# An inverted bottleneck expanded by quarters of the image instead of halves

## The diff under test

The expansion goes by quarters of 14 rows. Its units are (quarter, tile): four 128-channel tiles for each quarter, and the 64-channel tile once for each half, between its two quarters, 18 units of eight depthwise steps each. The padded planes become three of 16 rows in place of two of 30; a 128-channel unit has two chunks of matmuls, with two rows of overlap between neighbouring quarters. The depthwise results lie in two sets of a quarter, in turn, in the same space. Each quarter is projected in two chunks once its last unit is done, and the table has one run of steps, ages 2 to 77. The old values of three edge rows of x are kept, not one. A first tap waits for the projection two quarters back, and the 64-channel tile's for the one before. Further, many calls of the helper `wait`, which leaves out a wait for a constant of zero or less, are written as plain `wait_ge`; all of these have positive values.

```diff
+def part_rows(q):
+    top = max(QUART * q - 1, 0)
+    return top, min(QUART * q + QUART + 1, H) - top
...
-PARTS = [1 if u % KT == KT - 1 else 2 for u in range(2 * KT)]
-PART0 = [sum(PARTS[:u]) for u in range(2 * KT + 1)]
+UNITS = [(2 * s + b, k) for s in range(2) for b in range(2) for k in range(KT) if k < KT - 1 or b == 0]
+N_U = len(UNITS)
+U_OF = {x: h for h, x in enumerate(UNITS)}
+LAST_OF = [max(U_OF[a, k] for a, k in UNITS if a == q or (a == q - q % 2 and k == KT - 1)) for q in range(4)]
+HB = 3
+TILES = [x for x in UNITS if x[1] < KT - 1]
+
+def chunks(h):
+    return 4 if UNITS[h][1] == KT - 1 else 2
...
-    weight = [1.0] * (PART0[KT] * TAPS1)
-    bounds = ((2, MIDDLE), (MIDDLE + 6, TICKS - 6))
+    weight = [1.0] * (N_U * TAPS1)
+    first, end = 2, TICKS - 6
...
-    for u in range(2 * KT):
-        first = steps[TAPS1 * PART0[u]]
-        for c in range(4):
-            products.append((max(first - 6 + c, 0) if u else c // 2, "unit", u, c))
-        products.append((max(first - 2, 1), "tap", u, 0))
-        products.append((steps[TAPS1 * PART0[u + 1] - 1] + 1, "relu", u, 0))
-    for s in range(2):
-        for c in range(4):
-            products.append((steps[TAPS1 * PART0[KT * (s + 1)] - 1] + 2 + c, "project", s, c))
+    for h in range(N_U):
+        first = steps[TAPS1 * h]
+        for c in range(chunks(h)):
+            products.append((max(first - 2 - chunks(h) + c, 0) if h else c // 2, "unit", h, c))
+        products.append((max(first - 2, 1), "tap", h, 0))
+        products.append((steps[TAPS1 * h + TAPS1 - 1] + 1, "relu", h, 0))
+    for q in range(4):
+        for c in range(2):
+            products.append((steps[TAPS1 * LAST_OF[q] + TAPS1 - 1] + 2 + c, "project", q, c))
...
-        hbuf = sb("hbuf", [P, 2, 30, 58])
+        hbuf = sb("hbuf", [P, HB, QUART + 2, 58])
-        xedge = sb("xedge", [C, W])
+        xedge = sb("xedge", [C, 3, W])
...
-        def dwtile(k):
-            n = HALF * W if k < 4 else QUART * W
-            return dwo[:, k * HALF * W:k * HALF * W + n]
+        def dwtile(q, k):
+            n = QUART * W
+            at = (4 * (q % 2) + k) * n if k < 4 else 8 * n
+            return dwo[:, at:at + n]
...
             def product(ex, name, u, c):
...
-                    if s == 1 and c == 0:
-                        wait(pe, s_edge, ex.at(1, 1))
-                        pe.matmul(bank[:, 0:W], w1, xedge[:, :], start=True, stop=True)
-                        mm = pe.matmul(bank[:, W:rows * W], w1, xb[:, ex.par, HALF * W:(r + rows) * W], start=True, stop=True)
+                    if q > 0 and c == 0:
+                        pe.wait_ge(s_edge, ex.at(1, 1))
+                        pe.matmul(bank[:, 0:W], w1, xedge[:, q - 1, :], start=True, stop=True)
+                        mm = pe.matmul(bank[:, W:rows * W], w1, xb[:, ex.par, (r + 1) * W:(r + rows) * W], start=True, stop=True)
...
-                    wait(pe, s_relu, ex.at(2 * KT, KT * (u + 1)))
+                    pe.wait_ge(s_relu, ex.at(N_U, LAST_OF[u] + 1))
...
             def first_tap(ex, u):
...
-                wait(act, s_l0mm, ex.at(N_L0, L0_USE["project", 0, 3] + 1 if s else 0))
+                free = q - 2 if k < 4 else q - 1
+                wait(act, s_l0mm, ex.at(N_L0, L0_USE["project", free, 1] + 1 if free >= 0 else 0))
...
             def depthwise(ex, n):
...
-                dve.scalar_tensor_tensor(out=ends if tap == TAPS1 - 1 else acc, in0=hb[:, top:top + QUART, dx:dx + W],
+                dve.scalar_tensor_tensor(out=ends if tap == TAPS1 - 1 else acc, in0=hb[:, dy:dy + QUART, dx:dx + W],
...
             def residual(ex, s, c):
-                r = HALF * s + CH * c
+                r = QUART * s + CH * c
```

More of the change, by code:

```diff
@@ L187, in expand_schedule @@
         other[t + DVE_LAG] += {"rows_and_weights": 2.5, "corners": 0.4, "scale": 1.5, "cols0": 0.25, "cols1": 0.25, "pooled": 3.0}.get(name, 0)
-    weight = [1.0] * (PART0[KT] * TAPS1)
-    bounds = ((2, MIDDLE), (MIDDLE + 6, TICKS - 6))
+    weight = [1.0] * (N_U * TAPS1)
+    first, end = 2, TICKS - 6
     steps, products = [], []
[L191 to L202, removed]
-    for u in range(2 * KT):
-        first = steps[TAPS1 * PART0[u]]
-        for c in range(4):
-            products.append((max(first - 6 + c, 0) if u else c // 2, "unit", u, c))
-        products.append((max(first - 2, 1), "tap", u, 0))
-        products.append((steps[TAPS1 * PART0[u + 1] - 1] + 1, "relu", u, 0))
-    for s in range(2):
-        for c in range(4):
-            products.append((steps[TAPS1 * PART0[KT * (s + 1)] - 1] + 2 + c, "project", s, c))
+    span = [(START + age) % TICKS for age in range(first, end)]
+    level = (sum(weight) + sum(other[t] for t in span)) / len(span)
+    room = [max(level - other[t], 0.3) for t in span]
+    scale = sum(weight) / sum(room)
+    t, left = 0, room[0] * scale
+    for w in weight:
+        while left < w / 2 and t < len(span) - 1:
+            t += 1
+            left += room[t] * scale
+        steps.append(first + t)
+        left -= w
+    for h in range(N_U):
[7 more added lines that the diff above has]
+            products.append((steps[TAPS1 * LAST_OF[q] + TAPS1 - 1] + 2 + c, "project", q, c))
     return steps, sorted(products, key=lambda x: x[0])
@@ L217 @@
 N_DW = len(DW_TICK)
+CLEARS = [U_OF[TILES[len(TILES) - 4 + b - HB]] + 1 for b in range(HB)]
+N_PAD = HB + 2 + HB
+PADS = []
+for _u, (_q, _k) in enumerate(UNITS):
+    if _k == KT - 1:
+        PADS.append(HB + 1 + (_q > 0))
+    else:
+        PADS.append(min(_k, HB - 1) + 1 if _q == 0 else HB + 2 + _k % HB + 1 if _q == 3 else 0)
 L0_USE = {x: n for n, x in enumerate(x[1:] for x in PRODUCTS if x[1] in ("unit", "project"))}
@@ L468, in iteration @@
                         w = min(ZCH, FLAT - q * ZCH)
-                        wait(sp, s_zev, sa.at(NT, t + 1))
+                        sp.wait_ge(s_zev, sa.at(NT, t + 1))
                         k = sa.slot(NZ, q, 2)
@@ L499, in iteration @@
                             if name == "spatial":
-                                wait(sp, s_sa, at.at(1, 1))
+                                sp.wait_ge(s_sa, at.at(1, 1))
                                 sp.sem_inc(s_sturn, 1)
@@ L527, in iteration @@
                     if tick == START - 1 and old is not None:
-                        wait(sp, s_x1, old.at(8, 8))
+                        sp.wait_ge(s_x1, old.at(8, 8))
                         sp.sem_inc(s_sturn, 1)
@@ L640, in turn_rows @@
                 if f == 1 and j == 0:
-                    wait(pe, s_y, at.at(7, 7))
+                    pe.wait_ge(s_y, at.at(7, 7))
                 for a in range(4):
@@ L650, in dft_rows @@
                 n = F_USE[f"rows{f}", "dft", j]
-                wait(pe, s_fev, at.at(N_F, F_USE[f"rows{f}", "turn", j] + 1))
+                pe.wait_ge(s_fev, at.at(N_F, F_USE[f"rows{f}", "turn", j] + 1))
                 bank = f_bank(at, n)
@@ L661, in turn_cols @@
                 bank = f_bank(at, n)
-                wait(pe, s_fev, at.at(N_F, F_USE[f"rows{f}", "dft", 6] + 1))
+                pe.wait_ge(s_fev, at.at(N_F, F_USE[f"rows{f}", "dft", 6] + 1))
                 for a in range(min(4, KW - 4 * g)):
@@ L669, in dft_cols @@
                 n = F_USE[f"cols{f}", "dft", g]
-                wait(pe, s_fev, at.at(N_F, F_USE[f"cols{f}", "turn", g] + 1))
+                pe.wait_ge(s_fev, at.at(N_F, F_USE[f"cols{f}", "turn", g] + 1))
                 bank = f_bank(at, n)
@@ L708, in attend @@
                     if j == 0:
-                        wait(pe, s_xsq, at.at(1, 1))
+                        pe.wait_ge(s_xsq, at.at(1, 1))
                     rows = [HALF * j + CH * q for q in range(4)]
@@ L723, in attend @@
                     b = small(at, name)
-                    wait(pe, s_map, at.at(256, 256))
+                    pe.wait_ge(s_map, at.at(256, 256))
                     pe.sem_inc(s_eturn, 1)
@@ L743, in attend @@
                     b = small(at, name)
-                    wait(pe, s_pool, at.at(5, 5))
+                    pe.wait_ge(s_pool, at.at(5, 5))
                     for i in range(3):
@@ L762, in attend @@
                     if j == 0:
-                        wait(pe, s_fq, at.at(16, 16))
+                        pe.wait_ge(s_fq, at.at(16, 16))
                     for tap in range(TAPS):
@@ L771, in turn_samples @@
             def turn_samples(sa, n):
-                wait(pe, s_mul, sa.at(N_TH, n + 1))
+                pe.wait_ge(s_mul, sa.at(N_TH, n + 1))
                 wait(pe, s_stev, sa.at(N_TH, n))
@@ L789, in turn_z @@
             def turn_z(sa, t):
-                wait(pe, s_z, sa.at(NT, t + 1))
+                pe.wait_ge(s_z, sa.at(NT, t + 1))
                 pe.transpose(y_bank[0:C, P:2 * P], zt[:, sa.slot(NT, t, 2), :], ident[:, :]).then_inc(s_ztr, 1)
@@ L852, in evacuate @@
                     return
+                s = q // 2
+                r, rows = chunk_rows(s, c)
                 if c == 0:
```

(53 more changed lines are left out.)

121 lines of the change are left out of this document (62 added, 59 removed).

## The computation

```python
def _L0_conv_ref(x, w1, g1, b1, m1, v1, wdw, gdw, bdw, mdw, vdw, w2, g2, b2, m2, v2):
    h = jnp.einsum('oc,bchw->bohw', w1, x)           # 96 -> 576 channels
    h = jax.nn.relu(_bn(h, g1, b1, m1, v1))
    h = _dwconv3x3(h, wdw)                           # 3x3 depthwise, padding 1
    h = jax.nn.relu(_bn(h, gdw, bdw, mdw, vdw))
    out = jnp.einsum('oc,bchw->bohw', w2, h)         # 576 -> 96 channels
    out = _bn(out, g2, b2, m2, v2)
    return x + out
# _L1_conv_ref: two FFT magnitudes, channel and spatial attention, a 3x3 convolution for offsets
# and gate, 9-tap deformable sampling (bilinear), batch norm over all images, x + ..., relu
```

## Where the time went without the edit

| what | value |
|---|---|
| time, median of 3 | 12787.22 us (12744.6 to 12799.67) |
| profiled execution, time and span | 12773.24 us, 12770.6 us |
| PE busy (matmul) | 10381.5 us, 81% |
| PE busy (weight load, beside matmul) | 8134.1 us, 64% |
| DVE busy | 10462.8 us, 82% |
| ACT busy | 5245.8 us, 41% |
| POOL busy (gathers) | 8169.2 us, 64% |
| chain that ended last | PE 50%, DVE 22%, issue 9%, ACT 7%, DMA 6% |
| granted TensorE clock | 0.776 |

### Its profile

The page is one execution under the profiler, slowest core; times in us unless marked ns, Lnnn a source line. Parts: engine busy times, 40 slices in busy tenths (PEclk is TensorE's granted clock), DMA queues, the critical chain, the costliest instruction groups (busy, mean ns, idle before and its releaser), DMA issues.

```text
span 12770.6 us, 200690 instructions
## 1 busy us (share of the span) xinstructions
PE 10381.5 (81%) x59590; PEld 8134.1 (64%) x59590; DVE 10462.8 (82%) x23247; ACT 5245.8 (41%) x9929; POOL 8169.2 (64%) x7204
## 2 busy tenths in 40 slices
PE   4788888888888888888888888888888888888740
PEld 1566666767666676766666666666767666677630
DVE  6688888988888898888889888888988888887542
ACT  2444444444444444444444444444444444444212
POOL 0076666667666666766666676666667666767750
PEclk7787777778778778887778888777878777778755
DMA  0154444455454445554444554444455444445569
GB/s 19 42 162 144 146 145 134 145 149 159 144 149 148 135 146 150 162 147 145 144 134 146 152 164 147 142 145 132 145 150 159 145 147 143 138 143 159 170 186 294
DMA packets 642153, 1869.61 MB, mean 146 GB/s; under 512 B 148072, under 2 KB 258160, under 8 KB 622583
## 3 DMA queue, kind: packets, MB, share of 16 engines
q0 software_dynamic: 460800, 1416.04, 37.9%
q1 hardware_dynamic: 180220, 439.85, 11.2%
HBM read 1573.36 MB, written 280.77 MB: 145 GB/s over the span
## 4 chain that ended last, share of the span: by engine, by line
PE 50%; DVE 22%; issue 9%; ACT 7%; DMA 6%; POOL 3%; SPq 2%; DVEq 0%; ACTq 0%; POOLq 0%
PE bank L766 15%; DVE sums L1119 10%; PE bank L786 10%; PE bank L624 6%; DVE gbuf L1251 6%; PE bank L613 5%; PE bank L778 4%; POOL gbuf L580 3%; DMA xb<-x_scratch 2%; DMA corner_scratch<-cort 2%; PE bank L654 2%; PE bank L673 2%; PE bank L756 1%; PE bank L690 1%; ACT hbuf L849 1%
## 5 line engine op out<-in xcount | busy, mean ns | idle before, releaser
L580 POOL DMA_INDIRECT gbuf<-corner_scratch,rowi x7200 | 8169.0, 1135 | 4188.0 <-issue 1970.4
L1251 DVE SCALAR_TENSOR_TENSOR gbuf<-gbuf,wts 128x192 f32<-128x192 f32 (+1 forms) x14400 | 4417.4, 361 | 575.3 <-DMA gbuf<-corner_scratch,rowi 545.7
L1119 DVE SCALAR_TENSOR_TENSOR sums<-hbuf,wdw,sums 128x784 f32<-128x784 f32 x3072 | 3173.0, 1033 | 66.0 <-issue 34.2
L786 PE MATMUL bank<-wd,samp 97*128 97x96 f32 x14400 | 2256.9, 326 | 19.8 <-ACT zc L1012 19.8
L786 PEld LDWEIGHTS bank<-wd,samp 97*128 97x128 f32 x14400 | 2205.6, 242 | 40.6 <-ACT samp L1001 32.5
L766 PE MATMUL bank<-wc,aux 102*128 102x164 f32 x14400 | 2188.7, 308 | 0.2 <-DMA aux<-freq_scratch 0.2
L766 PEld LDWEIGHTS bank<-wc,aux 102*128 102x128 f32 x14400 | 2108.4, 195 | 89.0 <-issue 19.1
L1001 ACT ACTIVATE samp<-bank 96x384 f32<-96x384 f32 x2400 | 1160.8, 484 | 1723.8 <-PE bank L778 1703.3
L613 PE MATMUL bank<-xb,w1t 96*128 96x392 f32 (+1 forms) x2240 | 1423.5, 729 | 436.8 <-ACT hbuf L849 399.1
L778 PE MATMUL bank<-ident,gbuf 128*96 128x128 f32 x7200 | 1469.9, 322 | 233.2 <-ACT samp L1001 168.5
L778 PEld LDWEIGHTS bank<-ident,gbuf 128*96 128x96 f32 x7200 | 937.4, 147 | 735.6 <-issue 586.1
(11 more groups left out here) (149 smaller groups left out, 9604.9 us busy)
## 6 DMA issues: line engine op xcount, KB each, us to landing
corner_scratch<-cort SPq DMA_DIRECT2D x416, 384.0 KB
gbuf<-corner_scratch,rowi POOLq DMA_INDIRECT x7200
gbuf<-z_scratch SPq DMA_DIRECT2D x32, 1200.0 KB, 12.8
xb<-in_x SPq DMA_DIRECT2D x32, 1176.0 KB
x_scratch<-xb SPq DMA_DIRECT2D x32, 1176.0 KB, 6.2
abuf<-sa_scratch SPq DMA_DIRECT2D x32, 1176.0 KB
xb<-x_scratch SPq DMA_DIRECT2D x32, 1176.0 KB, 16.5
out<-dwo SPq DMA_DIRECT2D x32, 1176.0 KB, 8.2
```

The lines of the kernel that those rows point to most:

```text
L580: pool.indirect_dma_start(out=gbuf[:, k, 4 * a:4 * a + 4, :].rearrange("p a c -> p (a c)"), out_offset=None, in_=corner_d[sa.par], in_offs ...
L786: mm = pe.matmul(y_bank[:, 0:C], samp[:, k, tap, :], wd[:, tap, :], start=(tap == 0), stop=(tap == TAPS - 1))
L1119: dve.scalar_tensor_tensor(out=ends if tap == TAPS1 - 1 else acc, in0=hb[:, top:top + QUART, dx:dx + W], scalar=wdw[:, k, tap + 1:tap + 2] ...
L1251: ins = dve.scalar_tensor_tensor(out=to, in0=step, scalar=wts[:, sa.par, t, THIRD * th + a, axis:axis + 1], in1=to, op0=ALU.mult, op1=ALU.add)
```

## Forecast, written ahead of the run

DVE and PE, both busy over 80%, were taken to bound the kernel in turns. Per image 7 + 2 - 1.3 - 0.5, about 7 us of some 372, gave 235 us over 33 images: 12550 us, range 12320 to 12800.

## Timing with the edit

New time over old: 1.0218, so slower.

The changed kernel took 13043.22 us (13038.42 to 13056.25); the kernel before took 12765.91 us beside it. The ratio is 1.0218, with a 95% interval of 1.0187 to 1.0249: slower by 2.2%.

The account below looks back on a forecast made before the run.

Parts of the forecast that it names:

- ACT's extra calls: On ACT, 16 calls split in 32: about 5.5 us more per image, nearly all hidden, 0.5 us counted as cost.
- the pause between the halves: Between an image's halves DVE idles about 18 us; 12 us of depthwise work was to fit there, 7 us gain counted.
- a discount (12 to 7 us): In the DVE-bound stretches losing 12 us, PE shares the bound in part, so only 7 us were counted.
- The shorter tail: After the last depthwise step, two projected chunks instead of four: about 2 us of residual waits given back.
- The overlap: Expansion matmuls on PE: 306 rows per image for 290, eight more small ones; about 2.5 us, half counted.
- The way to the other side: Amid dense depthwise work, DVE waits for ACT more often; ticks grow 3 us per image, 12890 us; slower given 0.17.

## Afterwards

### Why the prediction was wrong

The forecast was 12550 us, faster by 1.7%; the kernel took 13043.22 us, slower by 2.2%.

**The main cause, and the step that failed: "ACT's extra calls are nearly all hidden, 0.5 us per image."** The forecast counted the length of the 16 extra calls, called it hidden because ACT is busy for 41% of the span, and gave nothing for the waits that come with them. As to length it was right: the relus took 596.6 us in place of 499.1, 3.0 us per image. But each relu is also a join: ACT, which works in order, waits there until DVE has ended the unit, now 18 times per image in place of 10, and everything behind it waits too. Going by quarters put such a join (the relu of a quarter's last unit, then its projection) into ticks 5 to 7 of the 83 of a pass, amid the row and column transforms. There ACT waited 3.38 us for DVE at the relu; PE waited 4.58 us for the evictions behind it; its clock fell to the half level, and it ran 18 matmuls in 4.00 us in place of 2.15 and the first projected chunk in 5.92 in place of 3.62; and then DVE waited 7.00 us for that chunk. Ticks 5 to 8 went from 17.9 to 29.7 us per image, 11.8 us, where the whole net loss is 10.5.

With every relu and projection one tick later, the same work took 12676.73 us, 0.8% less than the kernel before, and these ticks 20.0 us. With the projections alone one tick later it took 12910.96 us, and the idle time and the half clock were still there; so the relu's tick, given the later projection, is worth 1.9 points. The relu's tick without the projection's was not tried. In two of 23 images the clock was back at its full level before the first projected chunk, and ticks 5 to 8 still took 26.24 and 26.65 us, against 30.1 on average in the other 21. So an estimate from these passes gives some 8.5 us (26.4 less 17.9) to the waits, and 3.7 us (30.1 less 26.4) to the longer half clock in the other 21; no run changed one without the other.

The sum of the waits does not tell: ACT's at the relus fell from 296.4 to 168.3 us in all. The kernel before waits longer, but not in ticks 5 to 8.

**"About 12 us of DVE work moves into the pause between the halves; the DVE-bound stretches lose it, 7 us counted."** This step failed too. The pause itself, in which DVE ran dry, was read rightly, but only 7 of the 144 depthwise steps of an image moved into it, not 12: the table of the changed kernel has 9 steps in ticks 21 to 27 in place of 2, and one step less in each of the other seven stretches of the pass. In one pass of each kernel the depthwise work in the pause rose from 2.18 us (3 steps) to 7.84 us (8 steps); the columns are the stretch, its length, DVE's busy time with these steps, clock, DMA:

```profile
6285.89:6326.17 40.28, 2.18 (x3) 0.80 0.57 162
6418.84:6447.96 29.12, 7.84 (x8) 0.70 0.61 173
```

Ticks 21 to 27 shrank from 41.2 to 28.9 us per image, 12.3 us. But part of that is two projected chunks that left for ticks 6 and 7, and ticks 28 to 30 grew by 7.1 us, so that the two stretches together gave back 5.2 us. And most stretches that gave up a step did not shrink: ticks 9 to 20 took 49.4 and 49.3 us, and ticks 31 to 55 grew. Ticks 56 to 69 went from 58.0 to 57.0 us, but there PE is the full engine (57.55 of 57.78 us before, 56.89 of 57.04 after). The prediction took a stretch with DVE at 97% for the typical one, and allowed for PE by a discount (12 to 7 us) without a row in which PE was the limit. Even with every relu and projection one tick later a mean pass took 372.3 us against 372.7 before, 0.4 us less where 7 were forecast.

**"The shorter tail gives back about 2 us."** The ticks from 70 to the next 5 gave back 7.6 us, two chunks of projection. But the third quarter's projection went into ticks 53 to 55, where PE has no idle time, and cost 7.5 us there: a wash.

**"The overlap costs 2.5 us of PE per image, half of it counted."** On PE it was 6.6 us (1684.0 to 1895.0 us on the expansion's lines, over 32 images): the extra rows and the eight extra small matmuls cost more than was worked out from the row count, and part of it came with the lower clock: with every relu and projection one tick later the same matmuls took 1814.4 us, at a mean clock of 0.795 in place of 0.769. On the path it was small, as counted: without the overlap the kernel took 12984.14 us, 59 us less, 1.8 us per image.

**The way to the other side, as named:** first taps and projections make DVE wait for ACT, 12890 us. The side was right, the place was not. The changed kernel lost by PE and ACT waiting for DVE, at the relu. With the residual adds two ticks later in DVE's order the kernel still took 12989.55 us, so DVE's own order was not what held it up.

What stays open: ticks 28 to 30 grew by 7.1 us and ticks 31 to 52 by 4.9. The first came down from 23.9 to 19.7 us with the projections a tick later, but ticks 21 to 27 then grew by 3.1, so most of that time only moved; the second stayed above 105 us in every run of the changed schedule, and only 0.8 us of it is the overlap's.

### What to carry to other kernels

A pause in one engine's work is not free room: count in the schedule how much work really moves there, look at which engine is the limit in each stretch from which work is to come and in each to which work goes, and count only what leaves a stretch that this work limits. When engines work in a fixed order, count joins as well as busy time: a short instruction on an idle engine that waits for the late engine also stops everything behind it in its own order, and the engine that waits for that. Leaving one tick more between the last step and its relu and projection was worth more (2.8% of the changed kernel's time) than the change meant to gain.

### What the runs showed of the hardware

In 21 of 23 images a wait of 3.77 to 4.58 us on PE cost more than its length: the clock fell to its half level and stayed there for the 18 matmuls behind the wait, in the pass shown 4.00 us in place of 2.15, and into the next projected chunk. In the other two, after waits of 4.30 and 4.58 us, it rose before that chunk, and the mean clock of the stretch was 0.93 and 0.94 in place of 0.78; so the length of the wait alone did not settle what it cost. With every relu and projection one tick later PE's longest wait there was 0.63 us, and in the pass shown the clock stayed at 1.00 over the whole stretch.
